# Moving two more units' worth of exponentials from ScalarE to VectorE in the attention of a fused block

**Profiler page.** One profiled execution on the slowest core, in us unless ns is written; L12 is line 12 of the kernel. 1 busy time (PEld: TensorE's weight loads), 2 busy tenths in 40 slices (PEclk: granted clock), 3 DMA queues, 4 the chain that ended last, 5 costly groups with the idle time before them and its releaser, 6 DMA issues.

```text
span 513.4 us, 8561 instructions; the slowest of 8 cores (511.6 to 513.4 us)
## 1 busy us (share of the span) xinstructions
PE 398.5 (78%) x3365; PEld 155.1 (30%) x3365; DVE 456.7 (89%) x567; ACT 479.7 (93%) x393; POOL 78.7 (15%) x104
## 2 busy tenths in 40 slices
PE   6999899787677897767768977767776666667896
PEld 4556434222222242212212322222221211112553
DVE  6888799999998989989988899999869899998765
ACT  4767999999999999999999999999999999999485
POOL 4015000012201120111110301021104030221200
PEclk9998599899999999999999999999999999999998
DMA  6000000000000000000000000000000000000001
GB/s 170 3 0 1 2 1 1 1 1 0 1 1 1 1 3 0 1 1 0 1 1 1 0 2 1 2 0 1 0 1 1 0 2 1 0 1 2 2 2 41
DMA packets 1912, 3.25 MB, mean 6 GB/s; under 512 B 208, under 2 KB 1488, under 8 KB 1872
## 3 DMA queue, kind: packets, MB, share of 16 engines
q1 hardware_dynamic: 1872, 2.71, 1.9%
HBM read 2.18 MB, written 0.52 MB: 5 GB/s over the span
## 4 chain that ended last, share of the span: by engine, by line
ACT 56%; issue 20%; PE 13%; ACTq 6%; DVE 4%; DMA 1%; POOL 1%; SPq 0%; DVEq 0%
ACT ex L1320 55%; ACTq L1292 6%; PE ffn_psum_a L579 1%; PE ffn_psum_c L579 1%; PE ffn_psum_a L557 1%; PE ffn_psum_a L427 1%; PE ffn_psum_c L588 1%; PE ffn_psum_a L588 1%; PE ffn_psum_a L337 1%; DMA x<-in_x_dram 1%; PE ffn_psum_c L557 1%; PE ffn_psum_a L607 1%; PE ffn_psum_c L607 1%; PE ffn_psum_c L598 1%; PE att_psum L1429 1%
## 5 line engine op out<-in xcount | busy, mean ns | idle before, releaser
L1320 ACT ACTIVATE ex<-st 128x2048 f32<-128x2048 f32 x230 | 414.5, 1902 | 0.2 <-PE att_psum L1429 0.2
L1429 PE MATMUL att_psum<-ex,v_now 128*32 128x512 f32 x2016 | 242.4, 604 | 96.5 <-ACT ex L1320 96.1
L1429 PEld LDWEIGHTS att_psum<-ex,v_now 128*32 128x32 f32 x2016 | 54.0, 110 | 241.2 <-ACT ex L1320 157.8
L1243 POOL TENSOR_TENSOR weighted<-weighted 128x512 f32<-128x512 f32 (+1 forms) x30 | 32.8, 1093 | 328.6 <-DVE ex L1596 182.0
L1596 DVE SCALAR_TENSOR_TENSOR ex<-ex,frac 128x2048 f32<-128x2048 f32 x21 | 49.0, 2332 | 0.3
L1589 DVE SCALAR_TENSOR_TENSOR frac<-frac,bits 128x2048 f32<-128x2048 f32 x21 | 48.2, 2295 | 0.4
L1585 DVE SCALAR_TENSOR_TENSOR ex<-frac 128x2048 f32<-128x2048 f32 x21 | 47.8, 2276 | 0.1
L1608 DVE STREAM_TRANSPOSE turned<-att_psum 128x512 f32<-128x512 f32 x63 | 43.8, 703 | 1.9 <-PE att_psum L1429 1.8
L1549 DVE COPY st<-att_psum 128x1024 f32<-128x1024 f32 x28 | 33.2, 1218 | 10.1 <-PE att_psum L449 10.1
L1535 DVE TENSOR_REDUCE peak<-att_psum 128x4 f32<-128x1024 f32 x28 | 33.3, 1218 | 3.5 <-PE att_psum L435 3.5
L1577 DVE TENSOR_SCALAR bits<-st,chan_bits 128x2048 uint32<-128x2048 f32 x21 | 27.4, 1302 | 0.7
(11 more groups left out here) (195 smaller groups left out, 429.7 us busy)
## 6 DMA issues: line engine op xcount, KB each, us to landing
groups<-in_groups_dram SPq DMA_DIRECT2D x1, 656.0 KB, 8.2
x<-in_x_dram SPq DMA_DIRECT2D x4, 128.0 KB, 3.8
out_dram<-x SPq DMA_DIRECT2D x4, 128.0 KB, 1.7
early<-in_early_dram SPq DMA_DIRECT2D x1, 392.0 KB, 5.8
late<-in_late_dram SPq DMA_DIRECT2D x1, 320.0 KB, 8.5
params<-in_params_dram SPq DMA_DIRECT2D x1, 167.0 KB, 4.1
params<-in_params_dram SPq DMA_DIRECT2D x1, 82.5 KB, 4.3
```

The lines of the kernel that those rows point to most:

```text
L1243: nc.gpsimd.tensor_tensor(weighted[:, 0:w], weighted[:, 0:w], weighted[:, w:2 * w], ALU.add).then_inc(halved, 1)
L1320: nc.scalar.activation(to.rearrange("p b k q -> p (b k q)"), rows.rearrange("p b k q -> p (b k q)"), ACT.Exp, scale=scale).then_inc(exp_do ...
L1429: ins = nc.tensor.matmul(psum[STRIP * b:STRIP * (b + 1), bank, :], v_now[:, b, kc, h * HPP + jj, :], ex[:, slots[0]:slots[1] + 1:slots[1] ...
```

**Timings so far.**

| what | value |
|---|---|
| median of 3 runs | 515.34 us (515.01 to 516.57) |
| the profiled execution: time, span | 515.18 us, 513.4 us |
| busy in the span: TensorE, VectorE, ScalarE, GpSimd | 78%, 89%, 93%, 15% |
| ScalarE, half a unit (128 x 1024, the first eight activations) | 1.04 us each |
| VectorE's wait for TensorE ahead of the tail's last transposes (at 475.06 us) | 1.82 us |
| VectorE's wait for the turned scores at the start of body 1 | 2.5 us |
| VectorE busy in 158 to 265 us (body 1) | 99.2 of 107 us |
| VectorE busy in 265 to 371 us (body 2) | 97.7 of 106 us |
| VectorE busy in 371 to 474 us (body 3) | 93.4 of 103 us |

**Computes.**

```python
cos_pm = jnp.cos(phase_modulators)
def wl_step(acc, wl):
    cpm, iw = wl
    m = cpm[None, :, None, None]
    scores = jnp.einsum('bhqd,bhkd->bhqk', Q * m, K * m) * SCALE
    scores = scores * jnp.cos(KERR * scores * scores)
    attn = jax.nn.softmax(scores, axis=-1)
    out = jnp.einsum('bhqk,bhkd->bhqd', attn, V)
    return (acc + out * iw, None)
acc, _ = jax.lax.scan(wl_step, acc0, (cos_pm, interference_weights))
combined = acc / WL_CHANNELS
```

**Patch.** Body 1 gets a sixth VectorE unit at cell 16, but only its last two batches: ScalarE does the first two (SHARED). Body 2 gets a sixth whole unit. Body 3 gets a seventh, again half, at cell 4. The cells of bodies 1 and 2 are spread anew. The passes, the activation and the added matmuls of a shared unit work on half the columns.

```diff
--- before.py
+++ after.py
@@ -889,7 +889,8 @@
 
 
 PASSES, LEAD = "IMQWEe", (7, 7, 6, 5, 4, 3)
-OFFLOADED = ((8, 14, 20, 26, 30), (6, 14, 20, 26, 30), (6, 14, 18, 24, 30), (6, 12, 16, 20, 24, 28))
+OFFLOADED = ((8, 14, 20, 26, 30), (6, 12, 16, 20, 26, 30), (6, 12, 16, 20, 26, 30), (4, 8, 12, 16, 20, 24, 28))
+SHARED = ((1, 16), (3, 4))
 SLOTS, VEC_SLOTS = 6, 2
 
 
@@ -899,13 +900,19 @@
             for name, lead in zip(PASSES, LEAD) if max(cell - lead, 0) == c]
 
 
+def batches_of(i, c):
+
+    return slice(BPQ // 2 if (i, c) in SHARED else 0, BPQ)
+
+
 def vec_units_before(i):
 
     return sum(len(body) for body in OFFLOADED[:i])
 
 
 
-TURNS = [(i, c) for i in range(BODIES) for c in range(CELLS) for _ in range(1 if c in OFFLOADED[i] else 2)]
+TURNS = [(i, c) for i in range(BODIES) for c in range(CELLS) 
+         for _ in range(1 if c in OFFLOADED[i] and (i, c) not in SHARED else 2)]
 
 
 def units_through(i, c):
@@ -1316,7 +1323,11 @@
                     if turn >= SLOTS:
                         body, read = TURNS[turn - SLOTS]
                         act.wait_ge(cell_done, body * CELLS + (read + 1))
-                    if turn < len(TURNS) - 1:
+                    if (i, c) in SHARED and turn % SLOTS == slots_of(i, c)[1]:
+                        nc.scalar.activation(to[:, 0:BPQ // 2].rearrange("p b k q -> p (b k q)"),
+                                             rows[:, 0:BPQ // 2].rearrange("p b k q -> p (b k q)"), ACT.Exp,
+                                             scale=scale).then_inc(exp_done, 1)
+                    elif turn < len(TURNS) - 1:
                         nc.scalar.activation(to.rearrange("p b k q -> p (b k q)"),
                                              rows.rearrange("p b k q -> p (b k q)"), ACT.Exp,
                                              scale=scale).then_inc(exp_done, 1)
@@ -1417,6 +1428,7 @@
                         unit = vec_units_before(i) + OFFLOADED[i].index(c)
                         pe.wait_ge(vec_exp_done, unit + 1)
                         slots.append(SLOTS + unit % VEC_SLOTS)
+                        by_vector = range(BPQ)[batches_of(i, c)]
                     group = i * WL + c // HPP
 
                     if jj == 0 and group >= 4:
@@ -1426,15 +1438,16 @@
                     bank = PV + (c // HPP) % 4
                     for kc in range(2):
                         for b in range(BPQ):
+                            second = slots[-1] if offloaded and b in by_vector else slots[1]
                             ins = nc.tensor.matmul(psum[STRIP * b:STRIP * (b + 1), bank, :],
                                                    v_now[:, b, kc, h * HPP + jj, :],
-                                                   ex[:, slots[0]:slots[1] + 1:slots[1] - slots[0], b, kc, :],
+                                                   ex[:, slots[0]:second + 1:second - slots[0], b, kc, :],
                                                    start=(jj == 0 and kc == 0), stop=(jj == 1 and kc == 1))
                     if offloaded:
 
                         power = bits[unit % VEC_SLOTS][:].bitcast(F32).rearrange("p (b k q) -> p b k q", b=BPQ, k=2)
                         for kc in range(2):
-                            for b in range(BPQ):
+                            for b in by_vector:
                                 ins = nc.tensor.matmul(psum[STRIP * b:STRIP * (b + 1), bank, SEQ:2 * SEQ],
                                                        v_const[:, b, kc, h, :], power[:, b, kc, :],
                                                        start=False, stop=False, skip_group_check=True)
@@ -1561,9 +1574,11 @@
 
                     c, unit = OFFLOADED[i][order], vec_units_before(i) + order
                     n, h = unit * (len(PASSES) - 1), c // PAIR_CELLS
-                    whole, part_of = bits[unit % VEC_SLOTS], frac
-                    e = ex[:, SLOTS + unit % VEC_SLOTS].rearrange("p b k q -> p (b k q)")
-                    power, m = whole[:].bitcast(F32), part_of[:].bitcast(F32)
+                    some = batches_of(i, c)
+                    columns = slice(some.start * BANK, BPQ * BANK)
+                    whole, part_of = bits[unit % VEC_SLOTS][:, columns], frac[:, columns]
+                    e = ex[:, SLOTS + unit % VEC_SLOTS, some].rearrange("p b k q -> p (b k q)")
+                    power, m = whole.bitcast(F32), part_of.bitcast(F32)
                     if name == "I":
                         scored = place("st", (1, BPQ - 1), i == 0, i == BODIES - 1) + 1 if h else 0
                         dve.wait_ge(work_used, bursts_before(i) + scored)
@@ -1574,11 +1589,11 @@
                             dve.wait_ge(cell_done, body * CELLS + cell + 1)
                         w = 2 * ((c % PAIR_CELLS) // HPP) + 1
                         factor = s.chan_bits[:, bass.ds(i * (HPG * WL) + (h * HPP + c % HPP) * WL + w, 1)]
-                        nc.vector.tensor_scalar(whole[:], st[:, h, c % HPP].rearrange("p b q -> p (b q)"), factor,
+                        nc.vector.tensor_scalar(whole, st[:, h, c % HPP, some].rearrange("p b q -> p (b q)"), factor,
                                                 float(EXP_TOP), ALU.mult, ALU.add).then_inc(pass_done, 1)
                     elif name == "M":
                         dve.wait_ge(pass_done, n + 1)
-                        nc.vector.tensor_scalar(part_of[:], whole[:], MANTISSA, ONE_BITS, ALU.bitwise_and,
+                        nc.vector.tensor_scalar(part_of, whole, MANTISSA, ONE_BITS, ALU.bitwise_and,
                                                 ALU.bitwise_or).then_inc(pass_done, 1)
                     elif name == "Q":
                         dve.wait_ge(pass_done, n + 2)
@@ -1590,7 +1605,7 @@
                                                        op1=ALU.mult).then_inc(pass_done, 1)
                     elif name == "E":
                         dve.wait_ge(pass_done, n + 4)
-                        nc.vector.tensor_scalar(whole[:], whole[:], EXPONENT, None, ALU.bitwise_and).then_inc(pass_done, 1)
+                        nc.vector.tensor_scalar(whole, whole, EXPONENT, None, ALU.bitwise_and).then_inc(pass_done, 1)
                     else:
                         dve.wait_ge(pass_done, n + 5)
                         nc.vector.scalar_tensor_tensor(out=e, in0=e, scalar=QQ, in1=m, op0=ALU.add,
```

**After the run.** The edit cost 0.89% of the run time.

The kernel became slower: 519.56 us (median of 7 runs, 518.57 to 521.52) against 515.34 us before. The ratio is 1.0089, with a 95% interval of 1.0077 to 1.0101, about 4.6 us. Ratios here leave out runs in which the cores of one die ran at a lower granted clock, and they are not quotients of the medians, which lie 4.2 us apart.

The account below looks back on a forecast made before the run. ScalarE paces the bodies, but VectorE was taken to decide the tail's start: ScalarE's 3.5 us gain is nearly all lost to 20.5 us of VectorE work in 20.2 us of room, giving 515.3 us, likely 512.2 to 517.8.

Parts of the forecast that it names:

- ScalarE gains 3.5 us: Bodies 1 to 3: one whole turn and two half turns leave ScalarE, saving 1.80 + 2 x 0.85 = 3.5 us.
- VectorE, not ScalarE, decides when the tail starts: End of the attention: VectorE's added work exceeds its room, 20.5 against 20.2 us, so it sets the tail's start.
- 20.2 us of room against 20.5 us of work: VectorE after body 0: 22.7 us of waits less 2.5 us unfillable, against one whole and two half added units.
- left unfilled at the start of body 1: VectorE's 2.5 us wait for turned scores there lies ahead of any added pass and cannot be filled.
- its slower outcome (517.5 us): Whole kernel: body 2's starting wait stays partly empty and GpSimd stretches VectorE's bitwise passes, about 517.5 us; slower, chance 0.25.
- passes stretched by GpSimd: VectorE's bitwise passes are stretched by GpSimd as some in body 3 are; a condition for about 517.5 us.
- small gaps: VectorE's small gaps between instructions would have to close too for a faster kernel, bound 511.8 us; faster, chance 0.33.
- The slots let ScalarE run on while VectorE is late: Six exponential slots let ScalarE continue, so the delay shows in the tail, where nearly all its 3.5 us is lost.
- VectorE falls behind in body 2: Body 2: a whole unit meets the least room there, so VectorE falls behind and stays behind to the end.

**Why the prediction was wrong.**

The main cause of the loss is VectorE: the three added units need about 21 us of it, and there is not that much free time where they stand. With the same kernel and only those passes cut to 64 columns the time fell from 519.56 to 513.49 us, below the 515.18 us of the kernel before on that chip. On core 0 VectorE's part of the attention ends 2.8 us later: ScalarE, which was to be earlier, starts its last activation 0.4 us later because it waits for VectorE's lateness on the way, and VectorE ends 2.4 us further behind it.

**ScalarE gains 3.5 us: right as a saving.** With the passes cut its last activation started 3.2 us earlier. In the change itself its new waits of 3.9 us (3.53 and 0.34) took that back.

**VectorE, not ScalarE, decides when the tail starts: right.** Before, VectorE waited 1.8 us for TensorE ahead of its last transpositions; after, it waits for nothing there and ends 5.8 us behind ScalarE's last activation instead of 3.4.

**20.2 us of room against 20.5 us of work, so a draw at 515.3 us: wrong.** This is the step that failed. From 158 us to the end of VectorE's part (477 us before, 480 us after, core 0) its busy time rose by 20.8 us (292.8 to 313.5), its waits fell by 18.7 us (22.7 to 4.0), and the short gaps between instructions grew by 0.9 us. The sum, 20.8 - 18.7 + 0.9 = 3.0 us, is the delay in these windows of whole microseconds (2.8 us by the last transposition itself), where the forecast had 0.3. More than half of the difference is wait that stayed: 4.0 us instead of the 2.5 us that the forecast left unfilled at the start of body 1. The other 1.5 us are at the start of body 2, which the forecast named as a condition of its slower outcome (517.5 us), and that condition came true. Its other condition, passes stretched by GpSimd, was not needed: the busy time rose by 20.8 us for the 20.5 counted. The rest is 0.9 us of small gaps, which the forecast left as they were, and 0.3 us of busy time.

**Behind the size stands a mistake of kind.** Waits of a whole stretch were added up as if any of them could take any pass. An engine that works through a list in order fills a wait only with work that stands ahead of it, or with lateness brought along. Two fifths of the waits, 9.3 of 22.7 us, are for turned scores at the starts of the bodies. With the two shared units alone the start of body 3 still had a wait of 4.3 us, while the end of VectorE's part came 0.4 us later although ScalarE was 1.9 us earlier. In the kernel before, VectorE was already busy 14.8 of every 15 us from 415 to 460 us: a look at windows by stage would have shown that body 3 could take nothing there. The Trainium skill, Perfetto Trace Analysis, section Identifying the Most-Contended Engine, takes the engine with the highest occupancy as the one to relieve. By whole spans the trace agrees that this is ScalarE (93% against 89%), and by the windows of body 3 it puts VectorE beside it.

**The slots let ScalarE run on while VectorE is late, so the delay shows only in the tail: wrong.** In the change ScalarE waits 3.5 us at the start of body 3 for the last scores, which VectorE copies behind the passes, and 0.3 us in body 2 for TensorE. That is more than its 3.2 us of saving. That VectorE falls behind in body 2 was right: with body 2's whole unit alone ScalarE lost 3.9 us (2.2 at the start of body 3, 1.7 in the middle of body 2), gained 1.8, and the kernel took 517.34 us. Putting the copies, and with them TensorE's matmuls for these scores, two cells earlier did not help (522.56 us): ScalarE then waited 3.2 us for TensorE, which had itself waited for VectorE. Whether the same units in other cells would fit was not tried.

**What lay outside the forecast.** On core 0 the end of VectorE's part moved by 2.8 us and the span by 3.2; the missing 0.4 us lies behind the attention (last section). The rest of the 4.2 us between the medians belongs to the slowest core, since the time is that of the last of eight. In the profiled execution, the slowest of the seven, the spans lie 4.0 us apart (515.7 to 519.7) instead of 1.8; in the execution of the median time they lie 2.5 us apart (515.3 to 517.8). On core 3, the slowest of the profiled one, ScalarE's whole units begin 1.4 us later than on core 0 (59.7 against 58.3), ahead of everything that the change touches, and VectorE's part ends 2.8 us later (482.9). Why the cores spread more is open.

**What to carry to other kernels.**

Before work is moved onto a second engine, look at that engine in windows of the stage that will receive it, and count only the waits that stand behind the new work and ahead of the point where its output is needed; a sum over the kernel promises room that an in-order list cannot reach. Here VectorE was at 98 to 99% of body 3 from 415 us on, and it set the end there, although its share of the whole span was 89%. And when two engines are both near full, taking 1.8 us off one for about 10.5 us on the other is worth it only where the second really stands still.

**What else the runs showed.**

TensorE's granted clock fell where VectorE was late. TensorE's busy time, granted clock, DMA share and GB/s in the middle of body 2 and from 476 us on, core 0 before and then after:

```profile
312.00:316.00 4.00, 3.10 (x28) 1.00 0.02 4
...
476.00:482.00 6.00, 5.83 (x39) 1.00 0.01 3
482.00:488.00 6.00, 4.81 (x34) 1.00 0.01 1
```

```profile
312.00:316.00 4.00, 4.00 (x40) 0.73 0.00 0
...
476.00:482.00 6.00, 3.54 (x30) 0.95 0.01 3
482.00:488.00 6.00, 5.65 (x22) 0.76 0.00 0
```

In body 2 TensorE waits 3.90 us for VectorE's reduction of the maxima, and the granted clock from 312 to 316 us is 0.73 instead of 1.00 of 2.4 GHz, a mixture of its two levels; on the other cores it is 0.50 to 0.79. With body 2's whole unit alone it was 0.50 there, and ScalarE waited 1.7 us behind it; with the added passes cut it stayed at 1.00 from 158 to 474 us. The kernel before has one such stretch, in body 0: TensorE waited 3.4 us for the maxima, and the clock was 0.50 from 100 to 104 us. At the end TensorE waits 2.46 us for VectorE's last transposition, where it showed no wait before, and the clock from 482 to 488 us falls from 1.00 to 0.76. The thirteen filler matmuls after it (L427) took 4.83 us instead of 3.25, and the stretch from that transposition to the end grew from 35.3 to 35.7 us. On core 3, the slowest, the clock of that window was 0.54 and the stretch 36.8 us (519.7 - 482.9). So the clock carries part of the loss as a consequence of VectorE's lateness; no run separates how much.

Some passes of VectorE stretch beside GpSimd, in the change on core 0 (start, duration, instruction):

```profile
394.00 2.95 POOL L1250 TENSOR_TENSOR weighted<-weighted 128x512 f32<-128x512 f32 x2 [21.92 <-DVE frac L1604]
397.03 2.38 POOL L1262 TENSOR_TENSOR part<-weighted 128x128 f32<-128x128 f32 x1
```

```profile
394.42 1.94 DVE L1608 TENSOR_SCALAR bits<-bits 128x2048 uint32<-128x2048 uint32 x1
396.40 2.71 DVE L1611 SCALAR_TENSOR_TENSOR ex<-ex,frac 128x2048 f32<-128x2048 f32 x1
```

The two passes lasted 1.94 and 2.71 us beside GpSimd's additions; their medians are 1.19 and 2.29 us. The kernel before has such passes too (the longest of the first line took 1.96 us), so they do not explain the loss, and as no run leaves GpSimd's work out, the cause of the stretch is not shown. The Trainium skill, SBUF — State Buffer, section SBUF: two separate sides, describes a port pair that VectorE and GpSimd share and that one of them holds for a whole instruction. The longer durations here agree with such a conflict.
